# Four-chunk index lists, four-step destination rows, and the three bf16 parts of the spread terms side by side

## The diff under test

The source indices are written to DRAM with the partition outermost, in runs of 16 bytes, so that one fetch brings four chunks (64 bytes to a partition); the destination rows come four steps to a fetch, 4 KB to a partition. Both have two buffers of four instead of four of one. `spread` issues one matmul of 48 columns for each of the four 128-edge tiles, in place of three of 16 columns summed in PSUM, and a VectorE reduction adds the three parts into SBUF. The tile `y_t` shares the memory of `q_gram`, one unused tile goes, and another shrinks.

```diff
-                for lst, pad, pads in ((src, src_pad, pad_s), (dst, dst_pad, pad_i)):
-                    sp.dma_start(pad[0:full, :], lst[0:full * CHUNK].rearrange("(a b) -> a b", b=CHUNK)).then_inc(scratch_out, 16)
...
+                sp.dma_start(dst_pad[0:full, :], dst[0:full * CHUNK].rearrange("(a b) -> a b", b=CHUNK)).then_inc(scratch_out, 16)
...
+                u4 = TILES_PER_CHUNK
+                last = rest // u4
+                sp.dma_start(src_lists[:, full:CHUNKS, :], pad_s[:, 0:(CHUNKS - full) * u4].rearrange("p (a u) -> p a u", u=u4)).then_inc(lists_padded, 16)
+                for q in range(4):
+                    lo, hi = q * full // 4, (q + 1) * full // 4
+                    sp.dma_start(src_lists[:, lo:hi, :], src[lo * CHUNK:hi * CHUNK].rearrange("(a p u) -> p a u", p=P, u=u4)).then_inc(scratch_out, 16)
+                sp.wait_ge(lists_padded, 16)
+                sp.dma_start(src_lists[0:last, full:full + 1, :].rearrange("p a u -> p (a u)"),
+                             src[full * CHUNK:E].rearrange("(p u) -> p u", u=u4)).then_inc(scratch_out, 16)
...
-                sp.wait_ge(scratch_out, (9 + TQ - T) * 16)
+                sp.wait_ge(scratch_out, (10 + TQ - T) * 16)
...
-                def fetch(ch, j):
-                    sp.dma_start(idx[j][:], src_pad[bass.ds(ch, 1), :].rearrange("a (p u) -> (a p) u", u=TC)).then_inc(idx_in[j], 16)
+                def fetch(ch, q):
+                    sp.dma_start(idx[q][:], src_lists[:, bass.ds(ch, R), :]).then_inc(idx_in[q], 16)
...
+                def body(ch, q, more):
                     for j in range(R):
-                        arrived(i * R + j, j)
-                        fetch(i * R + R + j, j)
...
+                        arrived(ch + j, j)
+                    if more:
+                        fetch(ch + 2 * R, q)
...
-                def load_dst(s, j):
-
-                    act.dma_start(dst_all[j][:], dst_bc[bass.ds(s, 1), :].broadcast_to([P, TC * P])).then_inc(dst_in[j], 16)
...
+                def load_dst(s, q):
+
+                    act.dma_start(dst_all[q][:].rearrange("p s e -> p (s e)"),
+                                  dst_bc[bass.ds(s, R), :].rearrange("(a s) e -> a (s e)", a=1).broadcast_to([P, R * TC * P])).then_inc(dst_in[q], 16)
...
-                    load_dst(s + R, j)
-                    select_turned(s + 3, (j + 3) % R)
+                    select_turned(s + 3, (k + 3) // R % 2, (j + 3) % R)
+                    if j == 1:
+                        load_dst(s - 1 + 2 * R, k // R % 2)
...
+                    dve.wait_ge(dst_spread, s + 1)
+                    dve.tensor_reduce(ends[j % 2][:], p_e(j).rearrange("p (u r a) -> p u a r", u=TC, r=3), AXX, ALU.add)
+                    dve.drain()
                     dve.wait_ge(chunks_in, need)
-                    dve.wait_ge(dst_spread, s + 1)
...
-                    pe3 = p_e(j).rearrange("p (u a) -> p u a", u=TC)
+                    pe3 = ends[j % 2]
...
                     for u in range(TC):
-                        for part in range(3):
-                            mm = pe.matmul(p_e(j)[:, u * 2 * H:(u + 1) * 2 * H], sel_t[j][:, u * P:(u + 1) * P],
-                                           adm_parts[:, bass.ds(b, 1), part, :].rearrange("p a f -> p (a f)"), start=(part == 0), stop=(part == 2))
+                        mm = pe.matmul(p_e(j)[:, u * 6 * H:(u + 1) * 6 * H], sel_t[j][:, u * P:(u + 1) * P],
+                                       adm_parts[:, bass.ds(b, 1), :, :].rearrange("p a r f -> p (a r f)"), start=True, stop=True)
                     mm.then_inc(dst_spread, 1)
```

More of the change, by code:

```diff
@@ L67 @@
 assert STEPS % OCT == 0 and GROUPS_Q * SPAN + OCT < STEPS and OCT % R == 0
-assert CHUNKS * CHUNK >= E and CHUNKS == OCT * (T - 1)
+assert CHUNKS % (2 * R) == 0 and CHUNKS * CHUNK >= E and CHUNKS == OCT * (T - 1)
 def wait(eng, sem, value):
@@ L140, in gps_layer @@
         qn_dram = nc.dram_tensor("qn_dram", (TQ * P, D), F32).ap()
-        src_pad = nc.dram_tensor("src_pad", (CHUNKS, CHUNK), I32).ap()
+        src_lists = nc.dram_tensor("src_lists", (P, CHUNKS, TILES_PER_CHUNK), I32).ap()
         dst_pad = nc.dram_tensor("dst_pad", (CHUNKS, CHUNK), I32).ap()
@@ L150, in gps_layer @@
         ident = sb("ident", [P, P])
-        iota_row = sb("iota_row", [P, P])
+        iota_row = sb("iota_row", [P, NEXP])
         iota_col = sb("iota_col", [P, 1])
@@ L156, in gps_layer @@
         iota_bf = sb("iota_bf", [P, P], BF16)
-        ident_bf = sb("ident_bf", [P, P], BF16)
         adm_parts = sb("adm_parts", [P, T, 3, 2 * H], BF16)
@@ L230, in gps_layer @@
             scratch_out = sem("scratch_out", c)
+            lists_padded = sem("lists_padded", c)
             ident_ready = sem("ident_ready", c)
@@ L275, in _ @@
                 rest = E - full * CHUNK
-                for lst, pad, pads in ((src, src_pad, pad_s), (dst, dst_pad, pad_i)):
-                    sp.dma_start(pad[0:full, :], lst[0:full * CHUNK].rearrange("(a b) -> a b", b=CHUNK)).then_inc(scratch_out, 16)
-                    sp.dma_start(pad[full:full + 1, 0:rest], lst[full * CHUNK:E].unsqueeze(0)).then_inc(scratch_out, 16)
-                    sp.dma_start(pad[full:full + 1, rest:CHUNK], pads[0:1, 0:CHUNK - rest]).then_inc(scratch_out, 16)
-                    sp.dma_start(pad[full + 1:CHUNKS, :], pads[0:CHUNKS - full - 1, :]).then_inc(scratch_out, 16)
+                sp.dma_start(dst_pad[0:full, :], dst[0:full * CHUNK].rearrange("(a b) -> a b", b=CHUNK)).then_inc(scratch_out, 16)
+                sp.dma_start(dst_pad[full:full + 1, 0:rest], dst[full * CHUNK:E].unsqueeze(0)).then_inc(scratch_out, 16)
+                sp.dma_start(dst_pad[full:full + 1, rest:CHUNK], pad_i[0:1, 0:CHUNK - rest]).then_inc(scratch_out, 16)
+                sp.dma_start(dst_pad[full + 1:CHUNKS, :], pad_i[0:CHUNKS - full - 1, :]).then_inc(scratch_out, 16)
+                u4 = TILES_PER_CHUNK
[7 more added lines that the diff above has]
+                             src[full * CHUNK:E].rearrange("(p u) -> p u", u=u4)).then_inc(scratch_out, 16)
                 sp.dma_start(slot_x[SPARE * SLOT_ROWS:(SPARE + 1) * SLOT_ROWS, :].rearrange("(t p) f -> p t f", p=P),
@@ L317, in _ @@
                 dve.wait_ge(iotas, 1)
-                dve.tensor_copy(iota_row[:], iota_i[:])
+                dve.tensor_copy(iota_row[:], iota_i[:, 0:NEXP])
                 dve.tensor_copy(iota_bf[:], iota_i[:])
@@ L322, in _ @@
                 dve.wait_ge(ident_ready, 1)
-                dve.tensor_copy(ident_bf[:], ident[:])
                 for half in range(2):
@@ L809, in gps_layer @@
         with ExitStack() as c:
-            idx = [sb(f"idx{i}", [P, TC], I32, ctx=c) for i in range(R)]
+            idx = [sb(f"idx{i}", [P, R, TC], I32, ctx=c) for i in range(2)]
             rows_g = sb("rows_g", [P, R, TC, ROW], ctx=c)
@@ L813, in gps_layer @@
             apart = [sb(f"apart{i}", [P, TC * P], BF16, ctx=c) for i in range(2)]
-            dst_all = [sb(f"dst_all{i}", [P, TC * P], BF16, ctx=c) for i in range(R)]
+            dst_all = [sb(f"dst_all{i}", [P, R, TC * P], BF16, ctx=c) for i in range(2)]
             sel = [sb(f"sel{i}", [P, TC, P], ctx=c) for i in range(R)]
@@ L817, in gps_layer @@
             lg = [sb(f"lg{i}", [P, TC, H], ctx=c) for i in range(2)]
+            ends = [sb(f"ends{i}", [P, TC, 2 * H], ctx=c) for i in range(2)]
             qs = sb("qs", [P, GT4, D], ctx=c)
@@ L822, in gps_layer @@
             feat = [sb(f"qfeat{i}", [P, GW], ctx=c) for i in range(FR)]
-            y_t = [sb(f"y_t{i}", [P, GW], ctx=c) for i in range(2)]
+            y_t = q_gram
             p_m = [ps(f"p_m{i}", [P, 512], c) for i in range(2)]
@@ L835, in gps_layer @@
             y_scaled = sem("y_scaled", c)
-            idx_in = [sem(f"idx_in{i}", c) for i in range(R)]
+            idx_in = [sem(f"idx_in{i}", c) for i in range(2)]
             chunks_in = sem("chunks_in", c)
@@ L840, in gps_layer @@
             sel_ready = sem("sel_ready", c)
-            dst_in = [sem(f"dst_in{i}", c) for i in range(R)]
+            dst_in = [sem(f"dst_in{i}", c) for i in range(2)]
             sel_t_ready = sem("sel_t_ready", c)
@@ L901, in p_e @@
             def p_e(j):
-                return p_sp[j % 2][:, 0:TC * 2 * H]
+                return p_sp[j % 2][:, 0:TC * 3 * 2 * H]
             def chunk_in(ch, j):
@@ L912, in last_use, with body @@
                     return pool.value_load(first_row[0:1, bass.ds(ch - (R - 1), 1)], min_val=1, max_val=STEPS)
-                def body(ch, j, done):
+                def body(ch, q, j, done):
                     if done is not None:
                         pool.wait_ge(msg_ready, done)
-                    pool.wait_ge(idx_in[j], (ch - j) * (16 // R) + 16)
+                    if j == 0:
+                        pool.wait_ge(idx_in[q], (ch - q * R) * (16 // R // 2) + 16)
                     pool.sem_inc(gather_opened, 1)
@@ L920, in body @@
```

(64 more changed lines are left out.)

## What the kernel has to compute

```python
xw = (x @ W).reshape(N, H, C)                   # N=6250, H=8, C=32
a_src = jnp.einsum('nhc,hc->nh', xw, att_src)
a_dst = jnp.einsum('nhc,hc->nh', xw, att_dst)
e = a_src[src] + a_dst[dst]                     # 200000 edges
e = jax.nn.leaky_relu(e, NEG_SLOPE)
m = jax.ops.segment_max(e, dst, num_segments=N)
ex = jnp.exp(e - m[dst])
denom = jax.ops.segment_sum(ex, dst, num_segments=N)
msg = xw[src] * (ex / (denom[dst] + EPS))[:, :, None]
out = jax.ops.segment_sum(msg, dst, num_segments=N)
...
x = x + relu(out + bias) + mixer(layernorm(x))
x = x + ffn(layernorm(x))
```

## The kernel as it stood

| | before |
|---|---|
| three timed runs, us | 3809.69 to 3810.27 |
| profiled execution, us | 3816.89 |
| its span, us | 3815.2 |
| mean granted TensorE clock | 0.833 |
| busy, share of the span: PE / DVE / ACT / POOL | 74% / 59% / 33% / 61% |
| gathers (L920, POOL) | 1568, mean 1083 ns |
| spread matmuls (L1133, PE) | 5304, mean 172 ns |

### Its profile

The page is one execution under the profiler, slowest core; times in us unless marked ns, Lnnn a source line. Parts: engine busy times, 40 slices in busy tenths (PEclk is TensorE's granted clock), DMA queues, the critical chain, the costliest instruction groups (busy, mean ns, idle before and its releaser), DMA issues. The chain is left out here.

```text
span 3815.2 us, 65560 instructions
## 1 busy us (share of the span) xinstructions
PE 2839.5 (74%) x15687; PEld 1873.0 (49%) x15688; DVE 2232.2 (59%) x4646; ACT 1271.2 (33%) x2615; POOL 2330.9 (61%) x2161
## 2 busy tenths in 40 slices
PE   4888857988888989898676676776766325999940
PEld 2444423545544445455454454554544324888830
DVE  5899975666666656566555555555555960111148
ACT  2333314544454454544333333333333001222210
POOL 2777746766666666666777777777776582000046
PEclk9999977999998899999777777777777557999975
DMA  4000004444444444444444444444444035777744
GB/s 129 29 29 28 30 25 117 120 114 113 118 116 114 112 110 115 115 112 113 122 122 122 121 122 121 121 121 122 122 120 109 28 127 178 233 232 233 231 128 138
DMA packets 335330, 451.46 MB, mean 118 GB/s; under 512 B 113998, under 2 KB 247660, under 8 KB 335190
## 3 DMA queue, kind: packets, MB, share of 16 engines
q0 software_dynamic: 91088, 256.16, 25.2%
q1 hardware_dynamic: 172806, 128.68, 11.5%
q10 hardware_dynamic: 71328, 65.57, 6.7%
HBM read 395.09 MB, written 56.69 MB: 118 GB/s over the span
## 5 line engine op out<-in xcount | busy, mean ns | idle before, releaser
L920 POOL DMA_INDIRECT rows_g<-node_rows,idx x1568 | 1698.5, 1083 | 685.8 <-issue 467.1
L1142 PE MATMUL p_m<-msg,sel 128*128 128x264 f32 x3520 | 1170.8, 489 | 199.9 <-DVE msg L1112 199.9
L1142 PEld LDWEIGHTS p_m<-msg,sel 128*128 128x128 f32 x3520 | 804.0, 240 | 368.2 <-issue 213.1
L1112 DVE TENSOR_TENSOR msg<-rows_g,msg 128x1024 f32<-128x1024 f32 x440 | 537.6, 1222 | 209.7 <-ACT msg L1015 197.0
L1133 PEld LDWEIGHTS p_sp<-adm_parts,sel_t 128*128 128x128 bf16 x5304 | 208.4, 98 | 428.4 <-issue 406.6
L1037 DVE TENSOR_TENSOR sel<-iota_bf,dst_t 128x512 f32<-128x512 bf16 x441 | 304.5, 691 | 186.1 <-issue 155.2
L1015 ACT ACTIVATE msg<-lg 128x32 f32<-128x32 f32 x440 | 99.8, 227 | 859.9 <-DVE lg L1106 794.0
L1133 PE MATMUL p_sp<-adm_parts,sel_t 128*128 x5304 | 241.9, 172 | 185.8 <-DVE lg L1106 173.9
L964 ACT ACTIVATE apart<-dst_all,iota_neg 128x512 bf16<-128x512 bf16 x443 | 319.3, 721 | 160.5 <-issue 97.9
L980 ACT ACTIVATE qfeat<-p_scr 128x512 f32<-128x512 f32 x442 | 241.4, 597 | 320.3 <-PE p_scr L1159 249.1
L967 ACT ACTIVATE sel_t<-apart,ones 128x512 bf16<-128x512 bf16 x443 | 319.7, 722 | 30.4
(11 more groups left out here) (304 smaller groups left out, 3182.4 us busy)
## 6 DMA issues: line engine op xcount, KB each, us to landing
dst_all<-dst_bc ACTq DMA_DIRECT2D x444, 128.0 KB
wa<-in_L_ffn_w_dram SPq DMA_DIRECT2D x64, 512.0 KB, 3.9
wb<-in_L_ffn_w_dram SPq DMA_DIRECT2D x64, 512.0 KB, 5.1
rows_g<-node_rows,idx POOLq DMA_INDIRECT x1568
xs<-slot_x SPq DMA_DIRECT2D x64, 256.0 KB, 3.2
slot_y<-ysb POOLq DMA_DIRECT2D x64, 256.0 KB, 4.4
bb<-in_L_ffn_b_dram SPq DMA_DIRECT2D x64, 128.0 KB, 5.1
qs<-qn_dram ACTq DMA_DIRECT2D x14, 512.0 KB, 4.7
```

The costliest lines, as they stand in the source:

```text
L920: pool.indirect_dma_start(rows_g[:, j, u, :], None, node_rows, bass.IndirectOffsetOnAxis(ap=idx[j][:, u:u + 1], axis=0)).then_inc(gathered ...
L1112: dve.tensor_tensor(m4, g3[:, :, 0:D].rearrange("p u (h e) -> p u h e", h=H), msg[j % 2][:, :, D:ROW].unsqueeze(3).broadcast_to([P, TC, H, ...
L1142: mm = pe.matmul(p_m[j % 2][:, 0:ROW], sel[j][:, u, :], msg[j % 2][:, u, :], start=(u == 0), stop=(u == TC - 1))
```

## On the chip

New time over old: 1.0236, so slower.

The changed kernel takes 3902.6 us (median of 8 runs) against 3813.6 us for the kernel before on the same chips: 1.0236 times as long, 95% interval 1.0217 to 1.0254. It is slower by some 89 us.

What follows compares the result with a forecast made beforehand. GpSimd was taken to bound the steps without queries, TensorE those with queries, and the list copy to lengthen the first block. The sum was 3810 - 38 + 78 = 3850 us, with 3775 to 3930 us holding it 8 times in 10.

Steps and rivals of the forecast that it cites:

- the term for this copy: First block: writing the source list to DRAM in 49,920 runs of 16 bytes adds 78 us, none of it hidden.
- the case that the destination is slower: First block: if the destination is written at a slower pace than engines or issue, the list copy costs 100 us or more.
- the bound of 27 us: First block: the list copy's cost for the engines alone, at 8.8 ns a packet over 16 engines.
- The spread's saving: 208 steps with queries: four matmuls for twelve save 0.2 us of TensorE time each, some 40 us, counted as 38.
- I expect nothing there: Steps without queries: GpSimd's gathers and issue gaps fill the whole 600 us, so the change leaves that loop alone.
- The strongest way to the other side: Short runs cost only 27 us less SyncE's wait, spread saves full 42 us: 3792 us; faster overall given 0.28.

## Afterwards

### Why the prediction was wrong

The direction was right and the size was not: 3850 us was predicted, 36 us slower than the kernel before on the chips of the result (40 us on the three runs known then), and 3902.6 us was measured, 89 us slower. That it still lies within the stated 3775 to 3930 us is in part luck, since two misses went against each other: the copy in the first block was 125 us dearer than counted, and the edge stage gave back 82 us more than counted.

**The main cause of the outcome is the copy of the source list in the first block**: 49,920 runs of 16 bytes written into DRAM take 205 us, all engines wait for them, and the store that ends the block moves from 46 to 249 us. With the list alone written in long rows again, and the rest of the change kept, the kernel takes 3701.0 us, 202 us less than the changed one and 3% less than the one before.

**The failed step is the term for this copy: 78 us, measured 203 us.** It was bounded by two rows that were not its like: the index queue's 8.8 ns a packet, which is for packets that land in SBUF, and the issue time of loads, also into SBUF, read as 0.7 ns a run. The issue does not grow so: the first of the copies, 12,416 runs, was issued in 0.65 us. I named the case that the destination is slower ("100 us or more") and gave it too little weight. With the same runs led into SBUF first, and one long store from there, the runs take 32 us and the kernel 3738.8 us; so the bound of 27 us was nearly good for SBUF and off by 7.5 times for DRAM. The engines were busy for only 38% of the copy, so it was no sum of packet times either. In two other runs with this copy it took 194 and 189 us.

The Trainium skill, "DMA: Bandwidth & Descriptors", section "Specifications", says that transfers under 512 bytes make the DMA read, modify and write. This case's runs agree in that 16-byte runs into DRAM cost 4.1 ns each against 0.64 ns into SBUF; they do not show that a read is the reason.

**The spread's saving was right for a step at the full clock, and left the clock out.** The forecast counted 38 us: 0.2 us of TensorE's time in each of the 208 steps with queries, less some waiting. A step that ran at the upper level of TensorE's clock (2.4 GHz) in both kernels became a median 0.20 us shorter, as forecast, but the stretch became 62 us shorter, not 38. Of these, 43 us lie in the steps touched by the lower level (1.2 GHz): the time at that level fell from 209 to 121 us, and the granted clock of the stretch rose from 0.91 to 0.95. With the spread alone put back the stretch was 57 us longer, with 208 us at the lower level. Part of this is not the change's: two kernels with the same edge stage spent 121 and 143 us there, and their stretches differ by 19 us.

**"I expect nothing there", of the steps with edges alone, was wrong: they became 58 us shorter.** The bound was read rightly: GpSimd's gathers fill this stretch in both kernels. What I took for fixed was a gather's duration. One gather a step started while VectorE's message product ran, and was held until about its end: 0.58 us a step before, 0.30 us after. Over eight kernels the stretch less this held time is 1023 to 1036 us, while the stretch itself goes from 1098 to 1200 us. The change moved the product 0.27 us earlier against the gathers; putting back the spread alone, or the destination rows alone, brought 34 and 25 us of the 58 back. The two act on different steps. Where VectorE waits for its gathered rows, the destination rows count: the gathered rows arrive 0.17 us later when each step fetches its own, and the held time is 0.48 us instead of 0.29. Where the rows are there already, the spread with its reduction counts: a step without them takes 3.4 us and its product starts 1.1 us after a gather's start, with them 4.1 us and 0.5 us, and the held time falls from 0.8 to 0.3 us. Whether it is the shorter spread or the added reduction that does this, no run separates. Two pauses that moved the product later in the kernel before raised the held time by 15 and 45 us and the stretch by 13 and 40 us.

The Trainium skill, "SBUF — State Buffer", section "Who interferes with whom", says that a VectorE instruction with two SBUF inputs contends with a GpSimd instruction that reads SBUF, and one with at most one such input, outside the two-port modes, does not. The trace agrees: 231 gathers that started inside the product, with two SBUF inputs, lost 0.297 us each after the change, and 196 that started inside the new reduction from PSUM lost under 0.003 us on the mean.

The strongest way to the other side (the copy costs 27 us, the kernel ends at 3792 us) named the right quantity with a figure that holds for SBUF alone.

### What to carry to other kernels

When a layout change moves small pieces from many fetches to one write, price the write by its own destination: runs of 16 bytes into DRAM cost over six times what they cost into SBUF here; leaving the list in rows kept the gains without the loss, and assembling it in SBUF kept them with 28 us of it. A stretch bound by one engine is not safe from changes on others: look in the timeline at which of its instructions are long and what runs as they start. And a stage that everything waits for is no place to hide preparation.

### What the runs showed of the hardware

- Writing 49,920 runs of 16 bytes from DRAM to DRAM took 205 us, 4.1 ns a run, with 16 engines 38% busy; from DRAM into SBUF 32 us, 0.64 ns a run.
- A gather on GpSimd that started in a VectorE multiply of two SBUF operands waited for about its end (0.58 us each before, 0.30 us after); one already started did not, and reductions or additions with a PSUM operand held none (under 0.003 us on the mean).
- Added work on VectorE of 0.41 and 0.68 us a step moved the product by only 0.07 and 0.29 us against the chunk's last gather.
- In the edge steps with queries TensorE was at the lower of its two clock levels for 209 us before and 121 us after; steps wholly at the upper level were equally long in two kernels with the same edge stage, and the 19 us between their stretches lay in the others.
